# Statistics, weight parts and the next layer's first unit moved across the seams of a six-layer transformer kernel, and a sum of squares moved ahead of a product

## The chip, the core and the metric

The kernel runs on one core of a Trainium2 chip. Its engines are named as in the profile: PE (TensorE, matrix products and transposes), DVE (VectorE), ACT (ScalarE), POOL (GpSimd) and SP (SyncE, which issues the DMAs). The metric is the device time of one execution in microseconds (us).

## What is computed

The reference takes 64 sequences of 64 tokens with 128 features. It runs a cross-attention once, and then a stack of six layers with their own weights, cut here to what matters:

```
x = x + tanh(g) * cross_attention(layernorm(x), ctx)
y = layernorm(x)
for i in range(6):
    t = shift_tokens(y)                       # half of the features come from the token before
    q, k, v = split(t @ Wqkv[i])              # 128 -> 3 * 1024, 16 heads of 64
    q = rotate(l2norm(q) * q_scale[i]); k = rotate(l2norm(k) * k_scale[i])
    y = y + local_attention(q, k, v) @ Wo[i]  # window of 32, softmax
    t = shift_tokens(y)
    h = layernorm(t) * g[i] + b[i]
    a, gate = split(h @ W1[i] + b1[i])        # 128 -> 2 * 341
    y = y + (a * gelu(gate)) @ W2[i] + b2[i]
x = x + tanh(g2) * y
```

`rotate(u)` is `u * cos + rotate_half(u) * sin`, with scales. The first product is called direct here, the second crossed, since its halves change places.

## The kernel before

**Work.** The 4096 tokens lie in 32 tiles of 128 rows. In a layer's attention a tile gives two units (8 heads each), so there are 64 units; `run_steps` gives each engine 64 steps, four to a turn of a loop, with the last four written out. Every step works on several units at once: step s ends unit s, and starts units up to s+4. The feed-forward part goes by 8 groups of four tiles. All weights come into one buffer `wcur`; POOL splits them into a high and a low part (`wqkv_hi` and `wqkv_lo`, `w1_hi` and `w1_lo`), and each product is three matmuls (high by high, low by high, high by low), so that it is exact enough.

**Attention, one unit.** PE: `project` (L729) writes q and k into two PSUM banks `QB`. ACT squares them (`squares_q`, `squares_k`). POOL folds the squares (`fold_squares` L415), DVE sums them (`sum_squares` L1096), POOL takes the power -0.5 (`inverse_norms` L420). DVE meanwhile forms the crossed product (`rotated` L1070), the direct one (`direct` L1080, in place in PSUM) and their sum (`add_products` L1086); POOL multiplies the sum by the inverse norms (`normalise` L428, its result is `qk`). PE transposes it (`transpose_qk` L756), ACT evacuates, PE forms the scores, DVE takes the maximum off (`row_max`, `less_max`), ACT the exponential (`exps`), PE transposes (`transpose_p` L747) and multiplies by v, DVE divides, PE transposes and projects out (`heads_out` L798), DVE adds to the residual (`residual` L1105). Every second step PE also transposes the next input tile (`transpose_x` L724, from `xc`, which SP fills with shifted tokens).

**Feed-forward, one group.** DVE takes statistics (`stats_tokens` L1182), POOL the inverse deviation (`frs`, L461 and L463), DVE normalises (`norm_tokens` L1193), PE transposes (`transposed` L869), ACT evacuates twice (`evac_xn` L591), POOL forms the low part `fx_lo` (L466), PE multiplies by W1 (`hidden` L876, 18 matmuls into six banks), ACT applies gelu, DVE gates (`gate` L1202), PE multiplies by W2 (`project_out` L891) and DVE adds to the residual (`add_out` L1210), which raises `f_res`.

**What sets the order.** Nothing schedules: each engine runs its own list as written, and waits on semaphores that count up. `hold(engine, semaphore, value)` is such a wait with a count of its own. In the last four steps some work of the first group is slipped in by `waiting`, a table from the step's number to a function. The seam from attention to feed-forward is the end of `run_steps`; the seam from a layer to the next lies at the end of the outer loop `Fori(0, DEPTH)`, which each engine has. There POOL splits the next layer's weights in two pieces (L407, L409), `wait_ge(S("w_split"), ...)` on PE (L849) waits for the first of them, and `project(l, 0, 0, 0, QB, ...)` starts unit 0. DVE builds the rotation tables (`build_table` L1151) for the next layer at the end of each layer.

The order of DVE around a step's end is, in its own lines:

```
            def step(l, i, k, waiting):
                s, n = 4 * i + k, l * UNITS + 4 * i + k + 1
                if within(i, k, 2):
                    sum_squares(l, s + 2, k % 2)
                if within(i, k, 3):
                    direct(l, s + 3)
                residual(l, s, 2 * i + (k - 1) // 2, Y if within(i, k, 1) else YL)
                ...
                if within(i, k, 4):
                    rotated(l, s + 4, k % 2)
                if k in waiting:
                    waiting[k]()
```

## Time and profile before

| | |
|---|---|
| median of 3 runs | 3646.42 us (3644.69 to 3646.75) |
| the profiled execution's own time | 3643.78 us |
| its span (first to last instruction) | 3642.0 us |
| PE busy | 3339.8 us, 92% of the span |
| DVE busy | 3073.9 us, 84% |
| POOL busy | 2753.1 us, 76% |
| ACT busy | 1968.5 us, 54% |
| mean granted TensorE clock | 0.968 |
| DMA | 5.3% of 16 engines' span |

Busy shares are means over stages with different limits. The first 366 us are the cross-attention, which the change leaves alone; then come six layers of about 543 us each, of which some 60 us are the feed-forward groups. A line such as L629 is that of a helper (`mm`), so many matmuls share it and are told apart by their operands. Rows of the timeline are: start in us, duration in us, engine, line, operation, output<-input, shape, count, and in brackets the idle time before it with what ended it.

### The profile page before, as it was taken

What the parts mean: (1) busy time and instruction counts of PE and PEld (TensorE: products, weight loads), DVE (VectorE), ACT (ScalarE), POOL (GpSimd) and SP (SyncE); (2) the same over time, 40 slices, a digit from 0 to 9 for tenths busy, and PEclk for the clock granted to TensorE, in tenths of its full rate; (3) what the DMA queues carried; (4) which work ended last, traced back from release to release, by engine and by line L of the source; (5) the groups of instructions that cost most, each with busy time, mean ns of one, the idle gap of its engine ahead of it and who ended that gap; (6) DMA issues with size and microseconds to landing.
All of it is one profiled execution on the core that took longest, in us unless ns stands there. A gap on an engine that the chain in (4) does not pass through costs nothing.

```text
span 3642.0 us, 119989 instructions
## 1 busy us (share of the span) xinstructions
PE 3339.8 (92%) x45750; PEld 2755.4 (76%) x45750; DVE 3073.9 (84%) x4961; ACT 1968.5 (54%) x3751; POOL 2753.1 (76%) x1892
## 2 busy tenths in 40 slices
PE   4776899998899998899998999998999998999997
PEld 3565688887788887788887788887788887788876
DVE  4887799996899995899996899995999995999985
ACT  1333566554556664565564566654565664556653
POOL 2333888884888884888884888884888884988882
PEclk9777999999999999999999999999999999999999
DMA  1000000000000000000000000000000000000000
GB/s 40 8 7 28 12 12 10 8 9 27 13 11 10 8 9 27 13 10 11 7 9 28 15 8 10 7 9 28 15 8 10 7 9 29 15 7 10 10 7 27
DMA packets 147824, 50.15 MB, mean 14 GB/s; under 512 B 124828, under 2 KB 146208, under 8 KB 146976
## 3 DMA queue, kind: packets, MB, share of 16 engines
q1 hardware_dynamic: 147744, 48.93, 5.3%
q8 instruction: 69, 1.13, 0.1%
q14 instruction: 11, 0.09, 0.0%
HBM read 21.75 MB, written 2.10 MB: 7 GB/s over the span
## 4 chain that ended last, share of the span: by engine, by line
PE 63%; DVE 13%; ACT 12%; issue 7%; POOL 3%; DVEq 1%; SPq 0%; DMA 0%; POOLq 0%; ACTq 0%
PE banks L629 43%; PE banks L763 10%; PE banks L752 7%; DVE t L1093 6%; ACT prob L542 6%; ACT sq L538 5%; PE banks L683 1%; DVE x_l L1000 1%; PE banks L727 1%; DVE x_nm L987 1%; POOL wqkv_lo L409 1%; PE banks L873 1%; PE banks L726 1%; DVE banks L1084 0%; DVE xf L1109 0%
## 5 line engine op out<-in xcount | busy, mean ns | idle before, releaser
L425 POOL TENSOR_TENSOR rinv<-rinv,neghalf 128x16 f32<-128x16 f32 x384 | 1123.5, 2926 | 31.9
L534 ACT ACTIVATE sq<-banks 128x512 f32<-128x512 f32 x384 | 229.7, 598 | 975.8 <-PE banks L629 975.8
L435 POOL TENSOR_TENSOR qk<-t,rinv 128x1024 f32<-128x1024 f32 x384 | 731.4, 1905 | 30.1
L629 PE MATMUL banks<-wqkv_hi,xs_hi 128*128 128x512 f32 (+1 forms) x1536 | 595.5, 388 | 41.9 <-issue 13.8
L1078 DVE TENSOR_TENSOR t<-banks,tab 128x1024 f32<-128x1024 f32 x384 | 470.4, 1225 | 137.4 <-ACT sq L538 137.3
L629 PE MATMUL banks<-wqkv_lo,xs_hi 128*128 128x512 f32 (+1 forms) x1536 | 523.1, 341 | 0.0
L629 PE MATMUL banks<-wqkv_hi,xs_lo 128*128 128x512 f32 (+1 forms) x1536 | 522.6, 340 | 0.0
L417 POOL TENSOR_TENSOR sq<-sq 128x512 f32<-128x512 f32 x384 | 491.8, 1281 | 22.0 <-ACT sq L538 16.0
L1084 DVE TENSOR_TENSOR banks<-banks,tab 128x1024 f32<-128x1024 f32 x384 | 469.8, 1224 | 0.2
L1093 DVE TENSOR_TENSOR t<-banks,t 128x1024 f32<-128x1024 f32 x384 | 467.8, 1218 | 1.0
L763 PE MATMUL banks<-ident,qk 128*128 128x128 f32 x3072 | 436.5, 280 | 16.7 <-POOL qk L435 16.7
L547 ACT ACTIVATE qkT<-banks 128x512 f32<-128x512 f32 x768 | 424.8, 623 | 17.6 <-PE banks L763 17.4
L629 PE MATMUL banks<-wcur,oT 128*128 128x128 f32 x3120 | 413.6, 276 | 4.1 <-ACT oT L571 4.1
L763 PEld LDWEIGHTS banks<-ident,qk 128*128 128x128 f32 x3072 | 342.2, 141 | 61.2 <-POOL qk L435 18.3
L629 PEld LDWEIGHTS banks<-wcur,oT 128*128 128x128 f32 x3120 | 379.6, 192 | 5.7 <-ACT oT L571 5.5
L629 PEld LDWEIGHTS banks<-wqkv_hi,xs_hi 128*128 128x128 f32 x1536 | 292.2, 190 | 101.5 <-DVE t L1093 52.9
L629 PEld LDWEIGHTS banks<-wqkv_hi,xs_lo 128*128 128x128 f32 x1536 | 291.1, 190 | 35.9
L629 PEld LDWEIGHTS banks<-wqkv_lo,xs_hi 128*128 128x128 f32 x1536 | 293.2, 191 | 17.9
L752 PE MATMUL banks<-ident,prob 128*128 128x128 f32 x1536 | 252.6, 287 | 38.4 <-ACT prob L542 11.0
L629 PEld LDWEIGHTS banks<-qkT 64*64 64x64 f32 x12288 | 216.9, 135 | 85.6 <-issue 85.6
L1122 DVE TENSOR_TENSOR prob<-banks,negmax 128x512 f32<-128x512 f32 x384 | 265.6, 692 | 13.3
L1139 DVE TENSOR_TENSOR o<-banks,rl 128x512 f32<-128x512 f32 x384 | 265.6, 692 | 13.2
(122 smaller groups left out, 6288.6 us busy)
## 6 DMA issues: line engine op xcount, KB each, us to landing
wcur<-in_L_ffn_Wqkv_dram SPq DMA_DIRECT2D x6, 1536.0 KB, 6.5
xc<-xf SPq DMA_DIRECT2D x193, 32.0 KB
xc<-xf SPq DMA_DIRECT2D x386, 15.8 KB
wide<-xf SPq DMA_DIRECT2D x48, 128.0 KB
wide<-xf SPq DMA_DIRECT2D x96, 63.0 KB
wcur<-in_L_ffn_Wo_dram SPq DMA_DIRECT2D x6, 512.0 KB, 7.6
xr<-in_x_dram SPq DMA_DIRECT2D x4, 512.0 KB, 6.8
ctxs<-in_ctx_dram SPq DMA_DIRECT2D x32, 64.0 KB, 1.8
```

The costliest lines, as they stand in the source:

```text
L417: pool.tensor_tensor(sq[:, k, :, :, 0:DH // 2], sq[:, k, :, :, 0:DH // 2], sq[:, k, :, :, DH // 2:DH], ALU.add).then_inc(S("a_fold"), 1)
L425: pool.tensor_tensor(rinv[:, k, :, :], rinv[:, k, :, :], neghalf[:, :].rearrange("p (a b) -> p a b", a=2), ALU.pow).then_inc(S("a_rinv"), 1)
L435: pool.tensor_tensor(qk[:, k, :, :, :], t1[:, k, :, :, :], rinv[:, k, :, :].unsqueeze(3).to_broadcast([P, 2, HH, DH]), ALU.mult).then_inc( ...
L547: act.activation(qkT[:, a, :, :], TB[:, a, :].rearrange("p (r q) -> p r q", q=P), ACT.Copy).then_inc(S("a_qT" if a == 0 else "a_kT"), 1)
L629: return pe.matmul(dst, a, b, start=start, stop=stop, skip_group_check=True)
L752: m = pe.transpose(RB[:, 1, P * r:P * r + P], prob[:, r, :, :].rearrange("p h k -> p (h k)"), ident[:, :])
L763: m = pe.transpose(TB[:, a, P * r:P * r + P], qk[:, k, a, 2 * r:2 * r + 2, :].rearrange("p h d -> p (h d)"), ident[:, :])
L1078: dve.tensor_tensor(dst, pair[:, :, ::-1, :], by, ALU.mult).then_inc(S("a_prod"), 1)
L1084: dve.tensor_tensor(whole, whole, tab[:, 0:2, :, :].rearrange("p a h d -> p (a h d)"), ALU.mult).then_inc(S("a_direct"), 1)
L1093: dve.tensor_tensor(t1[:, k, :, :, :].rearrange("p a h d -> p (a h d)"), src.rearrange("p a n -> p (a n)"), t2[:, k, :, :, :].rearrange("p ...
L1122: dve.tensor_tensor(prob[:, :, :, :].rearrange("p r h k -> p h r k"), SC, negmax[:, :, :].unsqueeze(3).to_broadcast([P, 2, PAIRS, SEQ]), A ...
L1139: dve.tensor_tensor(o[:, :, :, :].rearrange("p r h d -> p h r d"), OUT[:, :, :, 0:DH], rl[:, :, :, :].to_broadcast([P, 2, PAIRS, DH]), ALU ...
```

## The change

It has six parts.

1. **Step order on DVE.** `sum_squares` of a unit stood at the start of the next step, behind the `rotated` of the unit after; it now stands at the end of the step, ahead of that `rotated`. `direct` now follows `rotated` at once.
2. **Statistics of the first two groups.** `stats_tokens(1)` and `norm_tokens(1)` move into the last two attention steps on DVE. On POOL the inverse deviation of group 0 stands ahead of the split of W1, and that of group 1 follows the low part of group 0. On PE `transposed(1)` stands ahead of the last `heads_out`. In DVE's loop over groups `norm_tokens` stands last instead of first.
3. **Weight parts.** The split of the next layer's Wqkv is cut into six parts of 512 columns, and each part stands in POOL's loop over groups, behind the low part of groups 2 to 7. For layer 0 the six parts run in a loop ahead of the layers.
4. **The next layer's first unit.** `transpose_x(l + 1, 0)` stands ahead of the last `hidden`, into the bank FX. `project` of unit 0 (`first_project`) stands between the last `hidden` and the last `project_out`, which writes a third bank (FYL, `banks[:, 2]`) instead of FY. ACT's `evac_x` and squares, DVE's `split_x` and `rotated` of unit 0 move along; DVE's last `add_out` stands behind that `rotated`. At the head of the outer loop PE now waits for `f_res` and goes on with the second tile.
5. **SP** loads attention weights in the last layer too (its own again), since the parts and the first unit are issued there too.
6. The last layer does the work of parts 3 and 4 as well, for a layer that does not exist; nothing reads its result.

The diff, cut to its core:

```
+W_PARTS = 3 * INNER // (HEADS // 2 * DH)
+        FYL = banks[:, 2, :]
...
@@ sync
-                if not last:
-                    hold(sp, S("a_y"), (l + 1) * OUTS)
-                    load_attn(l + 1)
+                hold(sp, S("a_y"), (l + 1) * OUTS)
+                load_attn(l if last else l + 1)
@@ gpsimd
+            def split_weights(l, c):
+                part = bass.ds(c * HH * DH, HH * DH)
+                pool.tensor_copy(wqkv_hi[:, part], wcur[:, part]).then_inc(S("w_hi"), 1)
+                hold(pool, S("w_hi"), l * W_PARTS + c + 1)
+                pool.tensor_tensor(wqkv_lo[:, part], wcur[:, part], wqkv_hi[:, part].bitcast(fp32),
+                                   ALU.subtract).then_inc(S("w_split"), 1)
+            hold(pool, wa_loaded, 16 * ATTN_DMAS)
+            with pool.Fori(0, W_PARTS) as c:
+                split_weights(0, c)
             with pool.Fori(0, DEPTH) as l:
-                hold(pool, wa_loaded, (l + 1) * 16 * ATTN_DMAS)
-                for n in range(2):
-                    part = slice(2 * INNER * n, 2 * INNER + INNER * n)
...
+                def split_next(c):
+                    hold(pool, wa_loaded, (l + 2) * 16 * ATTN_DMAS)
+                    split_weights(l + 1, c)
...
+                inverse_deviations(0)
                 hold(pool, wm_loaded, (l + 1) * 16 * MLP_DMAS)
                 pool.tensor_copy(w1_hi[:, :], wcur[:, C_W1:C_W2]).then_inc(S("w1_hi_ready"), 1)
...
+                low_part(0)
+                inverse_deviations(1)
+                low_part(1)
+                with pool.Fori(2, GROUPS) as g:
+                    inverse_deviations(g)
+                    low_part(g)
+                    split_next(g - 2)
@@ scalar
+                evac_x(l + 1, 0, 0, FX)
                 gelus(GROUPS - 1)
-                evac_x(l + 1, 0, 0)
+                squares_q(l + 1, 0, 0, first=True)
+                squares_k(l + 1, 0, 0)
@@ tensor
+            def first_project(l, res):
+                pe.wait_ge(wa_loaded, (l + 1) * 16 * ATTN_DMAS)
+                pe.wait_ge(S("w_split"), l * W_PARTS + 4)
+                project(l, 0, 0, 0, QB, res)
+            transpose_x(0, 0, FX)
+            first_project(0, 0)
             with pe.Fori(0, DEPTH) as l:
-                pe.wait_ge(wa_loaded, (l + 1) * 16 * ATTN_DMAS)
-                pe.wait_ge(S("w_split"), 2 * l + 1)
-                project(l, 0, 0, 0, QB, l * GROUPS)
+                pe.wait_ge(S("f_res"), l * GROUPS)
                 transpose_x(l, 1)
...
                 run_steps(pe, l, step, {2: (first_norm, first_hidden), 3: (second_hidden, None)})
+                transposed(1)
                 heads_out((l + 1) * UNITS, 1, YL)
                 hold(pe, S("a_oT"), (l + 1) * UNITS)
                 hidden(0, (2,))
-                transposed(1)
...
+                pe.wait_ge(S("f_xT"), (l + 1) * GROUPS)
+                transpose_x(l + 1, 0, FX)
                 hidden(GROUPS - 1)
-                project_out(GROUPS - 1, lambda: transpose_x(l + 1, 0))
+                first_project(l + 1, (l + 1) * GROUPS - 1)
+                project_out(GROUPS - 1, FYL)
@@ vector
             def step(l, i, k, waiting):
-                if within(i, k, 2):
-                    sum_squares(l, s + 2, k % 2)
...
+                if within(i, k, 3):
+                    sum_squares(l, s + 3, (k + 3) % 2)
                 if within(i, k, 4):
                     rotated(l, s + 4, k % 2)
...
-                run_steps(dve, l, step, {0: lambda: stats_tokens(0), 1: lambda: norm_tokens(0)})
+                run_steps(dve, l, step, {0: lambda: stats_tokens(0), 1: lambda: norm_tokens(0), 2: lambda: stats_tokens(1),
+                                         3: lambda: norm_tokens(1)})
                 hold(dve, wm_loaded, (l + 1) * 16 * MLP_DMAS)
                 residual(l, UNITS, TILES - 1, YL)
-                stats_tokens(1)
                 with dve.Fori(0, GROUPS - 2) as g:
-                    norm_tokens(g + 1)
                     gate(g)
                     stats_tokens(g + 2)
                     add_out(g)
-                norm_tokens(GROUPS - 1)
+                    norm_tokens(g + 2)
                 gate(GROUPS - 2)
                 add_out(GROUPS - 2)
+                split_x(l + 1, 0, 0, FX)
                 build_table(l + 1, 2, "tab_crossed")
                 gate(GROUPS - 1)
-                split_x(l + 1, 0, 0)
                 build_table(l + 1, 0, "tab_direct")
-                add_out(GROUPS - 1)
+                dve.wait_ge(S("tab_crossed"), l + 2)
+                rotated(l + 1, 0, 0)
+                add_out(GROUPS - 1, FYL)
```

Three places in the engines' lists show what stands next to what. A row names line, operation, output<-input and shape, and in brackets the semaphores that it waits for.

POOL, from the end of attention to the end of the outer loop (`rinv` and `qk` are the last unit's, `fve` and `frs` the inverse deviation, `w_hi` and `w_lo` are W1's halves, `fx_lo` the low part). Before:

```order
L435 TENSOR_TENSOR qk<-t,rinv 128x1024 [waits a_trk,a_sum,a_rinv]
L455 CAST w_hi<-wcur 128x682 [waits wm_loaded]
L457 TENSOR_TENSOR w_lo<-wcur,w_hi 128x682 [waits w1_hi_ready]
L461 TENSOR_SCALAR fve<-fmv 128x4 [waits f_var]
L463 TENSOR_TENSOR frs<-fve,neghalf 128x4 [waits f_eps]
L466 TENSOR_TENSOR fx_lo<-x_qm,fx_hi 128x512 [waits f_xT]
```

Now (the cast of a part is printed as COPY, as its address comes from a register):

```order
L442 TENSOR_TENSOR qk<-t,rinv 128x1024 [waits a_trk,a_sum,a_rinv]
L464 TENSOR_SCALAR fve<-fmv 128x4 [waits f_var]
L466 TENSOR_TENSOR frs<-fve,neghalf 128x4 [waits f_eps]
L475 CAST w_hi<-wcur 128x682 [waits wm_loaded]
L477 TENSOR_TENSOR w_lo<-wcur,w_hi 128x682 [waits w1_hi_ready]
L471 TENSOR_TENSOR fx_lo<-x_qm,fx_hi 128x512 [waits f_xT]
L407 ISA [waits wa_loaded]
L407 COPY wqkv_hi<-wcur 128x512
L409 REGISTER_ALU [waits w_hi]
L409 TENSOR_TENSOR wqkv_lo<-wcur,wqkv_hi 128x512
L481 COMPARE_AND_BRANCH
```

The first inverse deviation moved ahead of W1's split, and a part of the next layer's weights stands between a group's low part and the next group's inverse deviation, which is the head of the loop that the branch goes back to.

PE, the end of the outer loop behind the last `hidden` (`fhT` is the gated hidden layer, `xs_hi` and `xs_lo` the next tile's halves). Before:

```order
L629 MATMUL banks<-wcur,fhT 128x128 [waits f_h]
L725 ISA [waits f_h]
L726 MATMUL banks<-ident,xc 128x128 [waits xc_loaded]
L727 MATMUL banks<-ident,xc 128x64
L629 MATMUL banks<-wcur,fhT 128x128 x4
L847 COMPARE_AND_BRANCH
```

Now:

```order
L871 REGISTER_ALU [waits wa_loaded]
L649 MATMUL banks<-wqkv_hi,xs_hi 128x512 [waits a_xlo,a_xhi,w_split]
L649 MATMUL banks<-wqkv_lo,xs_hi 128x512
L649 MATMUL banks<-wqkv_hi,xs_lo 128x512 [waits a_xlo]
L649 MATMUL banks<-wqkv_hi,xs_hi 128x512 [waits f_res]
L922 ISA
L649 MATMUL banks<-wcur,fhT 128x128 [waits f_h]
L876 COMPARE_AND_BRANCH
```

The six matmuls of unit 0 stand ahead of the last product with W2 and of the branch back; the transposes of the tile left this place for one ahead of `hidden`.

DVE, in the loop over attention steps, from the end of one step into the next (`t` is the crossed product or the sum, `prob` the scores less their maximum). Before:

```order
L1122 TENSOR_TENSOR prob<-banks,negmax 128x2x4x64 [waits a_ptr,a_max]
L1078 TENSOR_TENSOR t<-banks,tab 128x1024 [waits a_sq_k,a_sq_q]
L1103 TENSOR_REDUCE ssq<-sq 128x16 [waits a_fold,a_floor]
L1084 TENSOR_TENSOR banks<-banks,tab 128x1024 [waits a_prod]
L1109 TENSOR_TENSOR xf<-xf,banks 128x128
L1093 TENSOR_TENSOR t<-banks,t 128x1024 [waits a_direct,a_qk]
```

Now:

```order
L1150 TENSOR_TENSOR prob<-banks,negmax 128x2x4x64 [waits a_ptr,a_max]
L1131 TENSOR_REDUCE ssq<-sq 128x16 [waits a_fold,a_floor]
L1106 TENSOR_TENSOR t<-banks,tab 128x1024 [waits a_sq_k,a_sq_q]
L1112 TENSOR_TENSOR banks<-banks,tab 128x1024 [waits a_prod]
L1137 TENSOR_TENSOR xf<-xf,banks 128x128
L1121 TENSOR_TENSOR t<-banks,t 128x1024 [waits a_direct,a_qk]
```

The sum of squares changed places with the crossed product; the rest of the step stands as it stood.

## Rows read from the trace of the kernel before

**Rows 1.** The page, part 4: the chain that ended last, shares by engine.
```profile
PE 63%; DVE 13%; ACT 12%; issue 7%; POOL 3%; DVEq 1%; SPq 0%; DMA 0%; POOLq 0%; ACTq 0%
```

**Rows 2.** The chain in order of time, two attention steps (start, us, what).
```profile
809.45 3.19 PE banks L629 x72
...
816.72 1.23 DVE t L1093
817.99 1.69 PE banks L629 x6
...
820.19 0.63 ACT prob L542
```

**Rows 3.** Waits over the whole run: us in total, times, longest.
```profile
POOL rinv L423 <- DVE ssq L1103: 233.0, 370, 1.5
...
DVE t L1078 <- ACT sq L538: 137.3, 369, 5.4
```

**Rows 4.** Timeline of DVE in a step without a tile's transposes.
```profile
816.51 0.29 DVE L1109 TENSOR_TENSOR xf<-xf,banks 128x128 f32 x1 [0.20 <-PE banks L629]
```

**Rows 5.** Timeline of POOL where attention ends.
```profile
834.37 0.75 POOL L455 CAST w_hi<-wcur 128x682 fp32r<-128x682 f32 x1
...
837.34 1.04 POOL L463 TENSOR_TENSOR frs<-fve,neghalf 128x4 f32<-128x4 f32 x1
```

**Rows 6.** Timeline of DVE at the same seam.
```profile
838.41 1.11 DVE L1198 TENSOR_SCALAR x_p<-wide,fmv,frs 128x128 f32<-128x128 f32 x4 [5.01 <-POOL frs L463]
...
851.58 0.86 DVE L1186 BATCH_NORM_STATS2 fst<-wide 128x6 f32<-128x128 f32 x4
...
854.68 1.11 DVE L1198 TENSOR_SCALAR x_p<-wide,fmv,frs 128x128 f32 x4 [1.70 <-POOL frs L463]
855.71 2.06 DVE L1207 SCALAR_TENSOR_TENSOR fhT<-banks,wcur,x_p 128x512 f32<-128x512 f32 x3
```

**Rows 7.** Timeline of PE: the transposes of groups 0, 1 and 2.
```profile
839.58 0.66 PE L873 MATMUL banks<-ident,x_p 128*128 128x128 f32 x4 [2.94 <-DVE x_p L1198]
...
855.85 1.12 PE L873 MATMUL banks<-ident,x_p 128*128 128x128 f32 x4 [3.13 <-DVE x_p L1198]
...
864.56 0.60 PE L873 MATMUL banks<-ident,x_p 128*128 128x128 f32 x4
```

**Rows 8.** Timeline of PE, the transposes of group 3.
```profile
872.10 0.60 PE L873 MATMUL banks<-ident,x_p 128*128 128x128 f32 x4
```

**Rows 9.** Timeline of POOL and of DVE in the loop over groups.
```profile
868.50 1.03 POOL L463 TENSOR_TENSOR frs<-fve,neghalf 128x4 f32<-128x4 f32 x1
...
874.49 1.28 POOL L466 TENSOR_TENSOR fx_lo<-x_qm,fx_hi 128x512 fp32r<-128x512 f32 x1 [4.96 <-ACT x_qm L596]
...
869.69 1.12 DVE L1198 TENSOR_SCALAR x_p<-wide,fmv,frs 128x128 f32 x4 [0.99 <-POOL frs L463]
```

**Rows 10.** The split's two lines, all calls: ns least/median/most, first and last start.
```profile
L407 POOL CAST wqkv_hi<-wcur x12: 1035/1908/2037, 366.1 to 3087.4; 128x2048 fp32r<-128x2048 f32 x6, 128x1024 fp32r<-128x1024 f32 x6
...
L409 POOL TENSOR_TENSOR wqkv_lo<-wcur,wqkv_hi x12: 2363/3442/5320, 368.1 to 3089.6; 128x2048 fp32r<-128x2048 f32 x6, 128x1024 fp32r<-128x1024 f32 x6
```

**Rows 11.** DVE's table, beside the split and in the last layer without it.
```profile
906.21 2.67 DVE L1153 TENSOR_TENSOR tab<-rot,scales 128x1024 f32<-128x1024 f32 x1
...
3623.17 1.22 DVE L1153 TENSOR_TENSOR tab<-rot,scales 128x1024 f32<-128x1024 f32 x1
```

**Rows 12.** Timeline of PE across the outer loop's branch, first and second time.
```profile
911.12 2.05 PE L629 MATMUL banks<-wcur,fhT 128*128 128x128 f32 x16
916.13 0.50 PE L629 MATMUL banks<-wqkv_hi,xs_hi 128*128 128x512 f32 x1 [2.97 <-issue]
...
1460.99 0.49 PE L629 MATMUL banks<-wqkv_hi,xs_hi 128*128 128x512 f32 x1 [2.53 <-issue]
```

**Rows 13.** Timeline of POOL, the fold of unit 1 in the second layer.
```profile
922.00 1.25 POOL L417 TENSOR_TENSOR sq<-sq 128x512 f32<-128x512 f32 x1 [1.34 <-ACT sq L538]
```

**Rows 14.** Timeline of PE, the first product of layer 0.
```profile
372.78 0.79 PE L629 MATMUL banks<-wqkv_hi,xs_hi 128*128 128x512 f32 x1 [2.48 <-POOL wqkv_lo L409]
```

More of the change, by code:

```diff
@@ L452, in _, with inverse_deviations @@
                     normalise(UNITS - 2 + k, k)
[L454 to L458 removed]
+                def inverse_deviations(g):
                     G = l * GROUPS + g
@@ L573, in step @@
                     evac_v(n + 2, k)
-            evac_x(0, 0, 0)
+            evac_x(0, 0, 0, FX)
+            squares_q(0, 0, 0, first=True)
+            squares_k(0, 0, 0)
             with act.Fori(0, DEPTH) as l:
-                squares_q(l, 0, 0, first=True)
-                squares_k(l, 0, 0)
                 evac_x(l, 1, 1)
@@ L740, in project @@
                         pe.wait_ge(S("f_res"), res)
+                    if n == 0 and res is not None:
+                        pe.wait_ge(S("a_xlo"), l * TILES + t + 1)
                     mm(dst[:, n, :], xs_hi[:, par, 0:P], part(wqkv_hi, n), stop=False)
@@ L889, in hidden, with project_out @@
                         m.then_inc(S("f_hid"), 1)
-                def project_out(g, meanwhile=None):
-                    pe.wait_ge(S("f_res"), l * GROUPS + g)
+                def project_out(g, dst=FY):
+                    if dst is FY:
+                        pe.wait_ge(S("f_res"), l * GROUPS + g)
                     for j, (_, hn) in enumerate(HJ):
                         pe.wait_ge(S("f_h"), (l * GROUPS + g) * 3 + j + 1)
-                        if j == 1 and meanwhile is not None:
-                            meanwhile()
                         rows = hn + 1 if j == 2 else hn
                         for t in range(GT):
-                            m = mm(FY[:, P * t:P * t + P], fhT[0:rows, j, P * t:P * t + P],
+                            m = mm(dst[:, P * t:P * t + P], fhT[0:rows, j, P * t:P * t + P],
                                    wcur[0:rows, C_W2 + DM * j:C_W2 + DM * (j + 1)], start=j == 0 and t == 0, stop=j == 2)
@@ L1178, in _ @@
                 less_max(one)
+                sum_squares(l, 2, 0)
                 rotated(l, 3, 1)
```

45 lines of the change are left out of this document (19 added, 26 removed).

## The prediction

> **What bounds the kernel now.** I read the chain that ended last first. PE carries 63% of it, DVE 13%, ACT 12%, POOL 3% [rows 1]. In time order two attention steps show two kinds of step [rows 2]. In one, PE works through (72 matmuls, 3.19). In the other PE hands over to DVE: the residual follows PE at once (idle 0.20) [rows 4], the sum of the products takes 1.23, and `project` (1.69) waits for it; then come squares and exponential on ACT. Neither kind has DVE's crossed product or POOL's inverse norms on the chain.
>
> I then read the waits that the first part touches: POOL waits 233.0 us in all for DVE's sum of squares, and DVE waits 137.3 for ACT's squares ahead of the crossed product [rows 3]. Both look large, but they are off the chain.
>
> Last I read the two seams. From attention to feed-forward DVE idles 5.01 for the inverse deviation of group 0 [rows 6], as POOL has W1's split (from 834.37) ahead of it, and computes it at 837.34 [rows 5]. PE stands still for 2.94 and 3.13 ahead of the transposes of groups 0 and 1 [rows 7]. From layer to layer PE idles 2.97 and 2.53 behind the branch [rows 12], with "issue" named, not a semaphore.
>
> The sum is made on the profiled execution, 3643.78 us, which lies 2.6 below the median of 3646.42. A measurement here can tell about 0.2%, 7.3 us, from no change.
>
> **1. Step order on DVE: 0.** No work is added or removed in the 370 steps. POOL gets the sum sooner, but its product then waits for what PE and ACT set. DVE's wait for the squares can shrink by the length of the sum, and as the direct product then follows the crossed one at once, its own short wait shows. Ends: 0.01 per step, ±4 us in all; I take 0, as the chain has none of it [rows 2, 3].
>
> **2. Statistics of groups 0 and 1: -7.0 per layer.** Group 0's inverse deviation no longer stands behind the split, so its norm ends near 835.7 and not 839.5. PE's last `heads_out` then limits the transposes: near 836.8 where they were at 839.58, so 2.8 of the idle 2.94 goes [rows 7], and the last steps with it. At the end of attention, statistics, a wait of 1.70 and the norm of group 1 stand ahead of the gates of group 0: from 851.58 to 855.71, 4.1 us [rows 6]. They move into two steps in which DVE idles now, so the gates follow the residual. 2.8 + 4.1 = 6.9; followed through W2 and the next `hidden`, the transposes of group 2 come near 857.4 for 864.56, which is 7.2. Norm 0 now runs beside W1's split; I take 0.2 off for that. Ends: -6.2, if the moved statistics push the last steps by 0.8 (one call of 0.86 [rows 6]), and -7.6, if also the group 1 transposes shorten from 1.12 to 0.60 [rows 7]. POOL's split of W1 ends later by the power's 1.0 and its addition, but the first product that needs it is held by the low part of group 0.
>
> By the Trainium skill (GPSIMD Engine Reference, section 8, Key points) GpSimd shares SBUF interfaces with VectorE, and contends with VectorE instructions in a two-port mode or with two SBUF inputs. By that rule norm 0 would stretch as the table does, 1.11 to about 2.4, and the sum would be near -10 instead of the figure below (1.3 less in six layers, of which I had taken 0.2). The table, 2.67 beside the split and 1.22 without [rows 11], agrees that sharing costs; whether a norm pays the same no run here shows yet.
>
> **3. Weight parts: +4.6 per layer.** The dependence goes round a loop: low part of a group, then on POOL addition and power of the next deviation (1.03) [rows 9], DVE's norm (1.12, which already waits 0.99 for the power) [rows 9], PE's transposes, ACT's evacuation, the next low part. From the transposes of group 3 (872.10) [rows 8] to the end of the low part (874.49 + 1.28 = 875.77) [rows 9] is 3.67; from the same end of the group before to the next transposes 2.65: addition and power 1.31, norm up to 1.28, wake-up 0.06. Together 6.32. PE's period is 872.10 - 864.56 = 7.54 [rows 7, 8], so 1.22 of POOL's time is free in a turn.
>
> A part is a cast and a subtraction of 512 columns. The cast: 682 columns take 0.75 [rows 5], 1,024 take 1.035 at the least [rows 10], so 0.62 by their slope. The subtraction has the low part's shape, 1.28 [rows 9]. With 0.18 between them and 0.08 of loop, a part costs D = 2.15. The period becomes 6.32 + 2.15 = 8.47, 0.92 longer. A part stands ahead of the deviations of groups 3 to 7, so five intervals: +4.6. Ends: D = 1.93 (half of 1,024 columns for either, 0.52 and 1.18) gives +3.5; D = 2.73 (half of the slow call, 1.02, and a quarter of 5.32 [rows 10], with 0.2 of loop) gives +7.5. I take 2.15, from rows of nearly the same shape. The sixth part, behind group 7, is hidden by that group's W1 product. DVE's gates and `add_out` are queued behind the later norm, but they are ready early and only move along.
>
> **4. Seam from layer to layer: -1.2, five times.** PE has the same work on either side of the branch, and I take the idle time behind the branch as a price of the jump, since it is there all five times, between 2.5 and 3.0, and is ascribed to issue [rows 12]. It now lies behind the last product with W2. What goes is the fold's wait for ACT (1.34 in the second layer) [rows 13], as unit 0's squares are taken ahead. `rotated` and the later `add_out` on DVE end before the gap does, so the wait for `f_res` is covered; if the jump were free, that cover is gone, and the add (0.7) with its semaphore would be seen. The split and the tables no longer stand side by side (2.67 and 1.22) [rows 11], off the path. Ends: 0 (PE's list is as long), and -2.5 (the whole smaller gap is filled).
>
> **5. First and last layer, SP: +3.7.** In layer 0 the first product came 372.78 - 366.1 = 6.7 after the split began [rows 10, 14]; now it waits for four parts, 4 x 2.15 = 8.6: +2.0. In the last layer the six matmuls of a unit nobody reads (1.69) [rows 2] stand ahead of the last product: +1.7. Ends for the two together: +1 to +5. SP issues one layer's weight loads more, at the end of the last layer, while it has nothing else queued but the tile that follows: 0.
>
> **Sum.** 6 x (-7.0 + 4.6) + 5 x (-1.2) + 3.7 = -16.7: 3627.1 for the profiled execution, 3630 against the median.
>
> **Rivals.**
>
> *The parts fit.* If a part cost no more than the free 1.22, the +27.6 falls away: 3602. Against it, the low part's shape alone takes 1.28 [rows 9]. Chance 0.08.
>
> *The branch costs nothing by itself.* If PE's idle time there was really a wait for the parts, it goes with the parts moved: 1.9 more at each of five seams, 3621. Against it, the row names issue [rows 12], where layer 0's first product names the split [rows 14]. Chance 0.10. The Trainium skill (Runtime: NRT & Kernel Launch, Instruction fetch mechanics) says that a taken branch whose target is outside the current two-page window stalls until the page is fetched; by that the gap stays, and 3630 stands. The trace agrees with a gap of 2.97 and 2.53 at the branch; that it is a fetch no row shows.
>
> *The swap pays in the loop.* If DVE bounds some steps unseen, its wait of 137.3 [rows 3] less the new wait behind the crossed product (0.11 in 370 steps) is the most to gain, 97 us. A more likely size is 0.2 in every second step, 37 us: 3593. Against it, the chain [rows 2]. Chance 0.05.
>
> *Slower: the parts run beside DVE's work.* DVE's add, gates and norms then share with the parts what the table shared with the split. If the cast stretches as the table did, 2.2 times [rows 11], to 1.36, the subtraction is 1.33, and the gaps come to 0.38, D is 3.07, the period 9.39, and a layer pays 9.25: 6 x (-7.0 + 9.25) - 6.0 + 3.7 = +11.2, 3658. It decides from D = 2.7, where parts and seams cancel. Against it: while a part runs DVE has only the add (one operand in PSUM) or idles; for it, the split's own spread, 2.36 to 5.32 [rows 10]. Chance 0.15, of which 0.05 end within 0.2%.
>
> **How the numbers follow.** The forecast case has the remaining 0.62, of which some 0.11 end within 0.2% (parts at their upper end and the first seam at its lower). Faster by over 0.2% (below 3639): 0.08 + 0.10 + 0.05 + 0.51 = 0.74, of which I move 0.03 to the other side for waits that I have not seen: 0.71. Within: 0.05 + 0.11 = 0.16. Slower (above 3653.7): 0.10 + 0.03 = 0.13. The range runs from 3600, which takes in the parts that fit, to 3655, the slower rival with a little less contention; the gain in the loop and the worse part of the slower rival are outside.
>
> **What would show it.** Right: transposes of group 0 earlier by 2.8, of group 1 by 8 to 9, of group 2 by 7 against the end of attention; a group period of 8.4 to 8.5 with DVE's norm waiting 2 to 3 for POOL's power; parts of 2.1 on POOL; an idle of 2.5 to 3.0 on PE behind the last product with W2; steps of the attention loop as long as they are; the first product of layer 0 about 2 later. Wrong: a period of 7.5 (the parts fit) or above 9 (contention), a branch gap under 1, or attention steps shorter or longer by more than 0.02 each, which would outweigh all the rest.

## The result and the profile after

The changed kernel takes **3614.49 us** (median of 4 runs, 3612.99 to 3617.60) against 3646.59 for the kernel before (4 runs): ratio **0.9913**, 95% interval 0.9898 to 0.9928, or 32 us less (26 to 37). Forecast were 3630 in a range from 3600 to 3655, so the time lies inside it, but the gain is about twice the 16.7 of the sum.

Part of the difference lies ahead of everything that was edited. In the profile after, the split of layer 0 starts at 362.6 and not at 366.1 [rows 10], although the cross-attention before it is the same code. From that start to the end of the span it is 3642.0 - 366.1 = 3275.9 before and 3613.2 - 362.6 = 3250.6 after: **25.3 less**. In the twelve profiles of the experiments the split starts between 359.9 and 365.7; an execution of this first stage varies by some 6 us. So below, beside the ratios, stands the length "from the split": the span less the start of the first split.

By stage, from the starts of POOL's products (`qk`) and low parts (`fx_lo`) in both traces, means over the layers in us:

| stretch | before | after | times | together | forecast |
|---|---|---|---|---|---|
| split to unit 0 of layer 0 | 17.8 | 19.5 | 1 | +1.7 | +2.0 |
| unit 0 to unit 63 | 448.5 | 447.7 | 6 | -4.6 | 0 |
| unit 63 to low part of group 2 | 35.5 | 29.3 | 6 | -37.2 | -42.0 |
| low part of group 2 to group 7 | 37.7 | 41.1 | 6 | +20.4 | +27.6 |
| low part of group 7 to the next unit 0 | 21.5 | 20.0 | 5 | -7.6 | -6.0 |
| low part of group 7 to the end | 20.3 | 22.2 | 1 | +1.9 | +1.7 |
| sum | | | | -25.4 | -16.7 |

**Chain and waits.** The chain that ended last, by engine:

```profile
PE 57%; ACT 15%; DVE 13%; issue 9%; POOL 4%; DVEq 1%; POOLq 0%; SPq 0%; ACTq 0%; DMA 0%
```

Waits over the whole run (engine, line, releaser: us in total, times, longest):

```profile
POOL sq L424 <- ACT sq L556: 286.1, 372, 6.1
...
DVE xf L1137 <- PE banks L649: 181.0, 379, 1.6
...
DVE x_p L1227 <- POOL frs L466: 94.8, 42, 3.0
...
DVE t L1106 <- ACT sq L556: 20.1, 12, 7.1
```

POOL's wait for the sum of squares, 233.0 [rows 3], is no longer in the list; instead POOL waits 286.1 for ACT's squares. DVE's wait ahead of the crossed product fell from 137.3 [rows 3] to 20.1, and its wait for PE ahead of the residual rose from 97.0 to 181.0. The idle time has moved to other instructions, and the steps are as long as they were: in the trace the 46 steps in the middle of a layer take 7.21 and 7.06 in turn before, 7.22 and 7.06 after.

**The seam to the feed-forward part.** Timeline of POOL at the end of the first layer's attention, the place of [rows 5]:

```profile
829.25 1.90 POOL L442 TENSOR_TENSOR qk<-t,rinv 128x1024 f32<-128x1024 f32 x1
...
831.55 1.04 POOL L466 TENSOR_TENSOR frs<-fve,neghalf 128x4 f32<-128x4 f32 x1
832.55 0.75 POOL L475 CAST w_hi<-wcur 128x682 fp32r<-128x682 f32 x1
833.49 1.64 POOL L477 TENSOR_TENSOR w_lo<-wcur,w_hi 128x682 fp32r<-128x682 f32 x1 [0.18 <-POOL w_hi L475]
```

DVE there, the norms of groups 0 and 1 and the first gates:

```profile
832.63 2.84 DVE L1227 TENSOR_SCALAR x_p<-wide,fmv,frs 128x128 f32<-128x128 f32 x4 [1.21 <-POOL frs L466]
...
844.66 1.11 DVE L1227 TENSOR_SCALAR x_p<-wide,fmv,frs 128x128 f32<-128x128 f32 x4
...
847.68 1.41 DVE L1236 SCALAR_TENSOR_TENSOR fhT<-banks,wcur,x_p 128x512 f32<-128x512 f32 x2
```

PE, the transposes of groups 0, 2, 3 and 4:

```profile
835.52 0.66 PE L899 MATMUL banks<-ident,x_p 128*128 128x128 f32 x4 [0.87 <-DVE x_p L1227]
...
856.16 0.60 PE L899 MATMUL banks<-ident,x_p 128*128 128x128 f32 x4
...
864.46 0.66 PE L899 MATMUL banks<-ident,x_p 128*128 128x128 f32 x4 [0.60 <-DVE x_p L1227]
...
872.68 0.66 PE L899 MATMUL banks<-ident,x_p 128*128 128x128 f32 x4 [0.44 <-DVE x_p L1227]
```

The inverse deviation now precedes W1's split, as meant. The gates begin at 847.68, where [rows 6] has 855.71, but 3.3 of that difference lie ahead of unit 63's product. Counted from the start of that product the gates gain 4.8 (18.4 for 23.2). The transposes of group 0 come only 0.8 earlier (6.3 for 7.1), and those of group 2 come 6.2 earlier on the mean of the layers (26.9 for 33.1). Norm 0 runs from 832.63 to 835.47, beside the whole of the split, and takes 2.84, where norm 1 takes 1.11. PE stands still 0.87 for it.

**The loop over groups.** POOL, one turn, and DVE's norm in it:

```profile
875.00 1.27 POOL L471 TENSOR_TENSOR fx_lo<-x_qm,fx_hi 128x512 fp32r<-128x512 f32 x1 [3.52 <-ACT x_qm L614]
876.22 0.61 POOL L407 CAST wqkv_hi<-wcur  x1
877.08 1.29 POOL L409 TENSOR_TENSOR wqkv_lo<-wcur,wqkv_hi  x1 [0.25 <-POOL wqkv_hi L407]
878.34 0.23 POOL L464 TENSOR_SCALAR fve<-fmv 128x4 f32<-128x4 f32 x1
```

```profile
879.72 1.12 DVE L1227 TENSOR_SCALAR x_p<-wide,fmv,frs 128x128 f32 x4 [2.58 <-POOL frs L466]
```

A part costs 878.34 - 876.22 = 2.12, and the period of the transposes is 872.68 - 864.46 = 8.22, with DVE waiting 2.58 for POOL where it waited 0.99 [rows 9].

**The branch between layers.** PE, first and second time:

```profile
906.87 2.84 PE L649 MATMUL banks<-wcur,fhT 128*128 128x128 f32 x24
911.63 0.32 PE L746 MATMUL banks<-ident,xc 128*128 128x128 f32 x1 [1.93 <-issue]
...
1449.10 0.32 PE L746 MATMUL banks<-ident,xc 128*128 128x128 f32 x1 [1.59 <-DVE xf L1242]
...
1450.19 0.63 PE L649 MATMUL banks<-wqkv_lo,xs_hi 128*128 128x512 f32 x1
```

The idle time is still there, 1.59 to 1.93 at the five branches, down from 2.5 to 3.0 [rows 12]. After the second one a matmul takes 0.63 and not 0.39: the granted clock is 0.72 in the 6 us behind that idle time, a mean over its two levels (1.2 and 2.4 GHz), and 1.00 in the 3 us ahead. Behind the first and the fifth these matmuls keep 0.39, so the lower clock follows some of the branches only.

The branch itself stands in the trace too, as an instruction of PE's queue (`PEldq`). A row gives the least, median and longest time in ns. The outer loop before, the outer loop now, and the loop over attention steps (before):

```profile
L847 PEldq COMPARE_BRANCH  x6: 67/3842/4113, 911.6 to 3628.6; - x6
...
L876 PEldq COMPARE_BRANCH  x6: 76/3484/3713, 907.6 to 3598.9; - x6
...
L1244 PEldq COMPARE_BRANCH  x90: 76/208/243, 419.3 to 3534.5; - x90
```

The sixth branch of the outer loop is not taken and lasts 0.07 to 0.08. The five taken ones last 3.67 to 4.11 before and 3.38 to 3.71 now. The first one of now runs from 907.64 to 911.36, and PE works until 909.71 on products that were queued ahead of it; the rest is the idle time. In each of the five of now a transfer of the kind "instruction" begins 0.95 to 1.09 behind the start of the branch. It moves 16 KB in 0.93 to 1.27, and the longer it takes, the longer is the branch. The DMA view from 907.64 to 911.36 has one transfer (queue, kind: transfers, MB, share of 16 engines' time):

```profile
q8 instruction: 1, 0.02, 2.1%
```

### The profile page after: what moved, and what is told of

It is laid out like the page before. It is cut to its first block, busy times and chain, and to the rows that moved or that the text cites. A ratio compares the mean times of both kernels' runs of the same rounds, so it can differ in the third digit from the quotient of the medians.

```text
span 3613.2 us, 120006 instructions
## 1 busy us (share of the span) xinstructions
PE 3330.2 (92%) x45756; PEld 2744.2 (76%) x45756; DVE 3073.7 (85%) x4962; ACT 1975.1 (55%) x3753; POOL 2762.8 (76%) x1952
## 4 chain that ended last, share of the span: by engine, by line
PE 57%; ACT 15%; DVE 13%; issue 9%; POOL 4%; DVEq 1%; POOLq 0%; SPq 0%; ACTq 0%; DMA 0%
PE banks L649 36%; PE banks L785 10%; PE banks L774 7%; DVE t L1121 6%; ACT prob L560 6%; ACT sq L556 5%; ACT sq L552 2%; PE banks L703 1%; DVE x_l L1028 1%; PE banks L747 1%; POOL frs L466 1%; DVE x_p L1227 1%; DVE x_nm L1015 1%; ACT x_qm L614 1%; PE banks L899 1%
## 5 line engine op out<-in xcount | busy, mean ns | idle before, releaser
L424 POOL TENSOR_TENSOR sq<-sq 128x512 f32<-128x512 f32 x384 | 493.8, 1286 | 286.1 <-ACT sq L556 286.1
L1106 DVE TENSOR_TENSOR t<-banks,tab 128x1024 f32<-128x1024 f32 x385 | 467.9, 1215 | 20.1 <-ACT sq L556 20.1
L785 PE MATMUL banks<-ident,qk 128*128 128x128 f32 x3072 | 441.9, 282 | 23.2 <-POOL qk L442 23.2
```

What stands on the lines that cost most here:

```text
L424: pool.tensor_tensor(sq[:, k, :, :, 0:DH // 2], sq[:, k, :, :, 0:DH // 2], sq[:, k, :, :, DH // 2:DH], ALU.add).then_inc(S("a_fold"), 1)
L785: m = pe.transpose(TB[:, a, P * r:P * r + P], qk[:, k, a, 2 * r:2 * r + 2, :].rearrange("p h d -> p (h d)"), ident[:, :])
L1106: dve.tensor_tensor(dst, pair[:, :, ::-1, :], by, ALU.mult).then_inc(S("a_prod"), 1)
```

## The experiments

Three groups of four, each group timed with five rounds against the kernel before (3646.42, 3640.44 and 3642.13 in the three). All times below are compared through the ratio, and single profiles through the length from the split (after: 3250.6). Such a length varies: kernels with the same code there differ by up to 0.8 in the stretch from unit 0 to unit 63, which counts six times, and as much at the seam between layers, which counts five times. So a difference of some 4 to 5 us between two lengths shows nothing by itself.

| kernel | ratio to before, 95% interval | from the split, us |
|---|---|---|
| the change | 0.9913 (0.9898 to 0.9928) | 3250.6 |
| old step order | 0.9931 (0.9918 to 0.9945) | 3258.9 |
| no parts | 0.9848 (0.9834 to 0.9862) | 3226.4 |
| W1 behind the norm | 0.9884 (0.9868 to 0.9900) | 3244.3 |
| statistics and order alone | 0.9867 (0.9851 to 0.9883) | 3236.6 |
| part ahead of the low part | 0.9930 (0.9916 to 0.9943) | 3252.4 |
| part behind the norm | 0.9924 (0.9910 to 0.9938) | 3248.7 |
| wait behind unit 1 | 0.9924 (0.9911 to 0.9938) | 3246.8 |
| all three | 0.9915 (0.9901 to 0.9928) | 3244.7 |
| parts from group 3 | 0.9836 (0.9823 to 0.9850) | 3219.6 |
| statistics, order, W1 | 0.9849 (0.9835 to 0.9862) | 3225.1 |
| order alone | 0.9964 (0.9950 to 0.9978) | 3266.8 |
| no jump | 0.9874 (0.9859 to 0.9889) | 3233.3 |

### The old step order in the changed kernel

```diff
-                if within(i, k, 3):
-                    sum_squares(l, s + 3, (k + 3) % 2)
+                if within(i, k, 2):
+                    sum_squares(l, s + 2, k % 2)
                 if within(i, k, 3):
                     direct(l, s + 3)
```

> The changed kernel with the sum of squares back at the start of the next step on DVE, all else kept. Theory (the loop is bound by PE and its hand-overs, and the new order helps only where the loop ends): the steps of the attention loop stay at 7.22 and 7.06 in turn, and the last unit's product on POOL comes 0.6 later in each of six layers: +3.5, some 3618. Rival (DVE bounds steps of the loop, and the new order hid that): 0.1 or more in each of 370 steps, 3650 or above.

Measured: ratio 0.9931, 3258.9 from the split, 8.3 more than the change; the intervals of the two ratios overlap. The middle steps stay at 7.22 and 7.06: the rival falls. POOL's last two units, this kernel:

```profile
827.14 1.90 POOL L442 TENSOR_TENSOR qk<-t,rinv 128x1024 f32<-128x1024 f32 x1
830.57 0.25 POOL L430 TENSOR_SCALAR rinv<-ssq 128x16 f32<-128x16 f32 x1 [1.53 <-DVE ssq L1131]
...
833.91 1.91 POOL L442 TENSOR_TENSOR qk<-t,rinv 128x1024 f32<-128x1024 f32 x1
```

They lie 6.77 apart, where with the new order they lie 6.17 apart: the last sum of squares no longer stands behind the statistics of group 0. That is 0.6 in each layer. The first four steps of a layer are 1.1 longer here as well (28.4 for 27.4), which I had not expected. They lie behind the branch, where lengths vary by some tenths from layer to layer; the means are 27.8 and 28.4 in the two kernels with the old order and 27.0 to 27.6 in the twelve with the new one. So some of the 1.1 is the order's, and how much is open.

### The new step order alone

```diff
 # in the kernel before
+                if within(i, k, 3):
+                    sum_squares(l, s + 3, (k + 3) % 2)
                 if within(i, k, 4):
                     rotated(l, s + 4, k % 2)
```

> The kernel before with the new order of the sum of squares alone. Theory: the steps in the middle of the loop stay at 7.21 and 7.06, the last unit's product comes 0.6 earlier, and the first units 0.3 to 1.1 earlier, in six layers: 5 to 10 less than before. Rival 1 (nothing but the loop counts): 0. Rival 2 (DVE bounds steps): 37 or more less.

Measured: ratio 0.9964, 3266.8 from the split, 9.1 less than before, and the ratio's interval lies below 1. The middle steps are 7.21 and 7.06; the last interval falls from 6.77 to 6.17, the first four steps by 0.6, and the rest is at the seams. The theory holds; rival 1, on which my forecast of 0 rested, falls, and so does rival 2.

### No weight parts

```diff
                     low_part(g)
-                    split_next(g - 2)
```

> The changed kernel without the weight parts in POOL's loop over groups: the weights of layers 1 to 5 are never split, and each layer multiplies by the halves of the first. Theory (a part lengthens the loop from low part to low part): the period of groups 2 to 7 falls from 8.22 to 7.54, 0.68 x 5 x 6 = 20 less, some 3594. Rival (the order of norm and gates on DVE made the period, not the part): the period stays at 8.2 and the time at 3614.

PE's two waits for the split are adapted. The kernel leaves out the split of the weights of layers 1 to 5, so its result is not that of the reference.

Measured: ratio 0.9848, 24.2 less from the split. The period is 7.54, so a part of 2.12 costs a turn 0.68: the parts cost 20.4 of those 24.2, in the groups 2 to 7. The remaining 4 are spread over the other stretches, and no more than single profiles differ by.

### The split of W1 behind the norm of group 0

```diff
                 inverse_deviations(0)
+                hold(pool, S("f_xn"), l * GROUPS + 1)
                 hold(pool, wm_loaded, (l + 1) * 16 * MLP_DMAS)
```

> The changed kernel with one more wait on POOL: the split of W1 begins when DVE's norm of group 0 is done. Theory (norm 0 takes 2.84 instead of 1.11 because it shares with W1's split, and PE waits 0.87 for it): norm 0 takes 1.1, the transposes of group 0 start 0.87 earlier, 6 x 0.87 = 5 less, some 3609. Rival (the split, ending some 1.2 later, now holds the first product with W1): the transposes come earlier but that product doesn't, 3614 or above.

DVE and POOL in this kernel:

```profile
831.49 1.11 DVE L1228 TENSOR_SCALAR x_p<-wide,fmv,frs 128x128 f32<-128x128 f32 x4 [1.21 <-POOL frs L466]
```

```profile
832.97 0.75 POOL L476 CAST w_hi<-wcur 128x682 fp32r<-128x682 f32 x1 [1.52 <-DVE x_p L1228]
```

The norm takes 1.11, and the stretch from unit 63 to the low part of group 0 falls from 8.60 to 7.51: 1.09 in six layers, 6.5; from the split it is 6.3 less. The intervals of the two ratios overlap, so the time alone would not tell; the norm's row does, and so does the stretch. The sharing cost a little more than the 0.87 that PE waited in one place.

### Statistics and order alone

```diff
 # in the kernel before: the new step order, and of the change only
+                inverse_deviations(0)
                 hold(pool, wm_loaded, (l + 1) * 16 * MLP_DMAS)
...
+                transposed(1)
                 heads_out((l + 1) * UNITS, 1, YL)
...
-                stats_tokens(1)
...
+                    norm_tokens(g + 2)
```

> The kernel before with only the new step order and the moved statistics of groups 0 and 1; split and first unit stay at the head of the outer loop. Theory (the seam from attention to feed-forward gives 6.2 a layer and the end of the loop 0.55, and parts and first unit together cost more than they give): 6 x 6.75 = 40 less than before, some 3606, below the whole change. Rival (the parts and the first unit give the larger share): between 3614 and 3646, above the whole change.

Measured: ratio 0.9867, 14.0 less from the split than the whole change. So the parts and the moved first unit together cost more than they give. The period of the groups is 7.54, and the seam between layers 21.9 (before 21.5, the change 20.0).

### Parts ahead of the low part

```diff
                     inverse_deviations(g)
+                    split_next(g - 2)
                     low_part(g)
-                    split_next(g - 2)
```

> The changed kernel with each weight part ahead of its group's low part instead of behind it, where POOL idles 3.5 in a turn for ACT. Theory (the part is paid only because the next inverse deviation is queued behind it): the period falls from 8.22 to 7.5 to 7.8; the part then runs beside DVE's norm, which stretches from 1.1 to up to 2.8, and what of that is over the free 1.4 in a turn stays: 3594 to 3604. Rival (a part costs the turn its 2.1 wherever it stands): 8.2, 3614.

Measured: ratio 0.9930, nothing gained. DVE's norms in it, groups 3 and 4:

```profile
863.90 2.40 DVE L1227 TENSOR_SCALAR x_p<-wide,fmv,frs 128x128 f32 x4 [3.94 <-POOL frs L466]
...
874.19 2.43 DVE L1227 TENSOR_SCALAR x_p<-wide,fmv,frs 128x128 f32 x4 [0.87 <-POOL frs L466]
```

The norm stretches as expected, from 1.12 to 2.4. From group 4 on the turns are short again (7.5 to 7.6), but those of groups 2 and 3 take 10.2 and 9.0 from low part to low part. The next run shows why.

### Parts behind the norm

```diff
                     inverse_deviations(g)
+                    hold(pool, S("f_xn"), l * GROUPS + g + 1)
+                    split_next(g - 2)
                     low_part(g)
-                    split_next(g - 2)
```

> As the run with the part ahead of the low part, but POOL waits for the group's norm on DVE before it begins the part. Theory: norm keeps 1.1, the part fits into POOL's idle time (3.8 between norm and the next low part, for 2.1), the period is 7.54: some 3594. Rival (the gates behind the norm share with the part as the norm would): gates stretch from 0.75, the period stays above 7.8, 3602 or above.

Measured: ratio 0.9924, again nothing. POOL and PE in the turn of group 2:

```profile
859.27 0.61 POOL L407 CAST wqkv_hi<-wcur  x1 [5.89 <-DMA wcur<-in_L_ffn_Wo_dram]
```

```profile
862.67 0.50 PE L650 MATMUL banks<-fx_lo,w_hi 128*128 128x512 f32 x1 [2.98 <-POOL fx_lo L471]
```

The first part waits 5.89 for the next layer's weights to land. In the changed kernel the first part begins at 859.78, behind the low part, and has nothing to wait for; ahead of it, PE waits 2.98 for the low part, and then works at a granted clock of 0.76 for 7 us. The turns of groups 2 and 3 take 10.2 and 8.6, all later ones 7.54, and the gates keep 0.75 beside the parts. So neither of the two theories foresaw the result: the place is right, the first turn is too early.

### PE's wait behind unit 1

```diff
-        FYL = banks[:, 2, :]
+        FYL = banks[:, 3, :]
...
-                pe.wait_ge(S("f_res"), l * GROUPS)
                 transpose_x(l, 1)
                 project(l, 0, 0, 1, RB)
+                pe.wait_ge(S("f_res"), l * GROUPS)
```

> The changed kernel with PE's wait for the last addition (f_res) behind the product of unit 1 instead of at the head of the outer loop; the last product with W2 writes the fourth bank instead of the third for that. Theory (the idle time on PE of 1.6 to 1.9 at the branch is the jump itself): PE's transposes start as late as they did, 1.6 to 1.9 behind the last product, and the time stays at 3614. Rival (PE waits for the addition, 0.7, and takes 0.9 to 1.2 behind it to start): the idle time falls to about 1.0, five times 0.7, some 3611.

Timeline of PE at the first branch:

```profile
909.47 2.84 PE L649 MATMUL banks<-wcur,fhT 128*128 128x128 f32 x24
913.87 0.32 PE L746 MATMUL banks<-ident,xc 128*128 128x128 f32 x1 [1.57 <-issue]
```

The idle time is 1.44 to 1.66 at the five branches, where it was 1.59 to 1.93: 0.24 less on the mean, and 1.5 stays without the wait. Of the 0.24, 0.16 comes from this, that the taken branches themselves are shorter here (3.39 for 3.55), so at most 0.1 was the wait. The ratio, 0.9924, can't be told from the change's.

### No jump

```diff
-            with pe.Fori(0, DEPTH) as l:
+            for l in range(DEPTH):
```

> The changed kernel with PE's outer loop written out six times, so that PE has no branch between layers, and with the wait for the last addition behind the product of unit 1, as in the run with that alone. Theory (PE's idle time of 1.4 to 1.7 there is the jump): it falls below 0.5, five times 1.1, some 5 less than with the wait moved alone. Rival (PE pays it for the first instructions of a layer, jump or not): it stays at 1.4 or more, the time unchanged, or the longer list of instructions costs more.

PE at the end of the first layer (the last product with W2, and the transposes of the next):

```profile
904.80 1.73 PE L649 MATMUL banks<-wcur,fhT 128*128 128x128 f32 x14
906.37 0.27 PE L746 MATMUL banks<-ident,xc 128*128 128x128 f32 x1
```

The idle time is gone, and the seam between layers is 17.46 in all five, against 19.4 to 20.6 in the change. From the split it is 13.5 less than with the wait moved alone, 10.6 of it at the five seams, more than the expected 5. Of the 10.6, 8.4 is the idle time: 7.6 that is seen, and 0.16 at each seam, as without a gap a matmul begins 0.16 before the end of the one ahead. Most of the other 2.2 is the clock: with the wait moved alone, matmuls behind the third and the fifth branch took up to 0.63, where here none at the seam takes more than 0.40. The clock falls without a jump too, some 14 us further on and once in each of these five layers (matmuls of 0.63 at 919, 1455, 1990, 2524 and 3059). The ratio is 0.9874, for 0.9924 with the wait moved alone.

### All three, and then the parts from group 3

```diff
 # all three: part behind the norm, W1's split behind norm 0, PE's wait behind unit 1
```

> The changed kernel with three edits at once: parts behind the norm and ahead of the low part, W1's split behind the norm of group 0, PE's wait for the last addition behind the product of unit 1. Theory: the gains add, 20 + 5 + 0 to 3, some 3587 to 3590. Rival (they share one slack, or a part held back by the norm delays the next layer's first product): 3594 or above.

Measured: ratio 0.9915. The gains don't add, but not for the rival's reasons: the stall of group 2 is in this kernel too (turns of 10.2 and 9.3), and eats what the parts and W1's split would give. The last kernel of this line keeps the wait for the weights out of the turn of group 2; W1's split stays behind norm 0, and PE's wait is where the change has it:

```diff
+                inverse_deviations(2)
+                low_part(2)
-                with pool.Fori(2, GROUPS) as g:
+                with pool.Fori(3, GROUPS) as g:
                     inverse_deviations(g)
+                    hold(pool, S("f_xn"), l * GROUPS + g + 1)
+                    split_next(g - 3)
                     low_part(g)
-                    split_next(g - 2)
+                split_next(W_PARTS - 1)
```

> The changed kernel with the first five weight parts in the turns of groups 3 to 7, behind the group's norm and ahead of its low part, the sixth behind the last low part, and W1's split behind the norm of group 0. Theory (a part is free in POOL's idle time once its weights have landed; group 2 was too early for that): all periods 7.54 and no stall in group 2, 20 less than the whole change, and 6 less for W1's split: a ratio to before of 0.984, some 59 less than before. Rival (the fourth part now comes too late for the next layer's first product, or the gates share with the parts): a wait for the low half of the weights ahead of that product, or periods above 7.7; 0.987 or above, no better than statistics and order alone.

Measured: **3582.56 us, ratio 0.9836**, 31.0 less from the split than the change: the fastest kernel of the study. POOL in one turn, and the transposes of PE:

```profile
866.58 1.04 POOL L466 TENSOR_TENSOR frs<-fve,neghalf 128x4 f32<-128x4 f32 x1
869.23 0.61 POOL L407 CAST wqkv_hi<-wcur  x1 [1.61 <-DVE x_p L1232]
870.09 1.27 POOL L409 TENSOR_TENSOR wqkv_lo<-wcur,wqkv_hi  x1 [0.25 <-POOL wqkv_hi L407]
872.57 1.28 POOL L471 TENSOR_TENSOR fx_lo<-x_qm,fx_hi 128x512 fp32r<-128x512 f32 x1 [1.20 <-ACT x_qm L619]
```

```profile
862.64 0.60 PE L904 MATMUL banks<-ident,x_p 128*128 128x128 f32 x4
870.18 0.60 PE L904 MATMUL banks<-ident,x_p 128*128 128x128 f32 x4
```

The period is 7.54, with 1.20 of POOL's time still free behind the part. The same kernel with PE's loop written out as well was not tried.

### Statistics, order and W1, without parts and first unit

```diff
 # in the kernel with statistics and order alone
                 inverse_deviations(0)
+                hold(pool, S("f_xn"), l * GROUPS + 1)
```

> The kernel before with the new step order, the moved statistics, and W1's split behind the norm of group 0; no parts, no moved first unit. Theory (the seam's terms add, and the moved first unit is worth 1.9 at five seams less 3.6 at the two ends): 6.5 better than without the wait for the norm, 0.985, and some 6 slower than the kernel with the parts in POOL's idle time. Rival (the moved first unit gives nothing): the same time as that one.

Measured: ratio 0.9849, 5.5 slower from the split than the kernel with the parts in POOL's idle time. The ratios' intervals overlap; the times of the two kernels hardly do (3585.9 to 3588.5 against 3580.1 to 3586.1), and the stages agree with the theory: 21.0 at a seam between layers against 19.4, five times, less what the two ends cost. So of the 60 us that the fastest kernel gains, the order, the statistics and W1's split behind the norm give all but some 5.

## Why the prediction came out as it did

**Right in place and sign, but for the step order:** the first seam gives most, the parts take half of it back, the seam between layers gives a little, the ends cost 3.6 (forecast 3.7). The sum is short by 8.7 of the 25.4 that lie behind the first split. Its two largest misses have opposite signs: the first seam gave 4.8 less than the sum had, the parts cost 7.2 less. That they nearly cancel is luck. Term by term:

**Step order, 0: wrong, -5 to -9.** The step reads "0 ... as the chain has none of it". For the steps in the middle that held to 0.01. But the chain that I read was that of two middle steps [rows 2]. A step's order also decides what stands ahead of what where the loop ends: the last sum of squares stood behind the statistics, and cost 0.6 a layer. The chain of before has it there, some 8 us behind the steps that I read:

```profile
827.02 0.87 DVE fst L1186 x4
...
828.36 0.64 DVE ssq L1103
...
829.19 0.25 POOL rinv L423
```

The order alone measured 9.1 from the split, the undone order 8.3, and the stretch from unit 0 to unit 63 in the table 4.6.

**Seam to feed-forward, -7.0: measured -6.2.** Its two halves came out otherwise. The low part of group 0 gained 0.9 against unit 63 (8.6 for 9.5) and not 2.8; from there to the low part of group 2 the gain is 5.3 (20.7 for 26.0) and not 4.1. In the first half norm 0 beside W1's split was mis-sized: I took 0.2, and it was 1.1, as the run with the split behind the norm shows. Another 0.6 of that half lies ahead of unit 63, where the step order has it. The Trainium skill (GPSIMD Engine Reference, section 8, Key points) has GpSimd contend with VectorE instructions in a two-port mode or with two SBUF inputs. The trace agrees that sharing costs: norms of 2.84 beside the split and of 2.40 beside a part, for 1.11 alone; the gates, with one input in PSUM, keep 0.75. The case that the prediction worked out by that rule from the table's rows, and set aside for a smaller price, had the better number (1.3).

**Parts, +4.6 a layer: measured +3.4.** The part itself was right, 2.12 for 2.15. What was off is the rest of the loop: I summed it to 6.32 from a turn in which PE set the pace; when the loop itself set it, it took 8.22 - 2.12 = 6.10. Five times 0.22 is most of the difference. The pieces as they now are: 3.59 from the transposes to the end of the low part, where the sum had 3.67, and 2.56 from the end of the part to the next transposes, where it had 2.65; the norm in that takes 1.12 [rows 9], and the sum had 1.28. In such a sum every piece read from a turn with slack can hold some of the slack.

**Seam between layers, -1.2: measured -1.5, near by luck.** That the gap is the branch is shown: a taken one lasts 3.4 to 4.1, 1.5 of idle time stays with no wait behind it, and none is left without a branch. But the forecast left the idle time as it was, and it fell by 1.0 on the mean (1.76 for 2.77). So all else at this seam gave only 0.5. The wait of POOL's fold for ACT, which was to go, grew (5.18 in the second layer for the 1.34 of [rows 13]), because POOL now waits there for unit 1.

What shortened the idle time stands in the trace. PE has 2.07 of queued products to work on when it takes up the branch, 1.52 before, and the taken branches are 0.36 shorter (3.55 for 3.91). The wait for the weights' split has no part in it: in the trace of before the piece that PE waits for had ended at 913.30, and PE left the branch at 915.76. So the rival of a free branch falls. The Trainium skill (Runtime: NRT & Kernel Launch, Instruction fetch mechanics) says that a taken branch to a target outside the current window waits for a fetch; the trace agrees in that an instruction transfer falls into each of the five taken branches, and that the straight list has no gap. For which engine the transfer is, its row does not say. Why the branch is longer before than now is open.

**The other rivals.** The parts did not fit where they were put, and did where POOL idles. DVE's gates and additions did not stretch beside the parts (0.75 and 0.69 at most), so the slower rival falls; its price fits norms (2.40 to 2.43 beside a part), which the change kept away from the parts but not from W1's split.

**Left open.** The first stage was shorter by 3.5 in the profile after, and in eleven of the twelve others by 1.6 to 6.2, than in the one profile of before. Of the 3.5, 1.6 is the first wait for a DMA (21.8 before, 20.2 after); the rest has no explanation here.

## What to carry to other kernels

Work that is moved into an engine's idle time is free only if it stands at the idle time in that engine's own list: the same parts of 2.1 us cost 20 us behind the low part, and nothing visible between the norm and the low part, once their weights had landed. When a loop's order is changed, read its first and last turns apart from the middle ones. And look at what a moved instruction now runs beside, not only at what it waits for.

## What was not expected of the hardware

The branch at the end of PE's outer loop lasts 3.4 to 4.1 us when it is taken, where that of the loop over attention steps has a median of 0.21; PE hides 1.5 to 2.1 us of it behind products that are queued already. Behind some of these branches the granted clock then fell, and matmuls took 0.63 instead of 0.39. Writing the loop out gave 10.6 us at five seams, 8.4 of it idle time.

A norm of four instructions beside a cast and a subtraction on POOL took 2.4 to 2.84 instead of 1.11, while three instructions with an input in PSUM kept their 0.75. One by one, the first and the third instruction of the norm of 2.84 end at 833.39 and 835.21, 0.08 behind the ends of POOL's cast (833.31) and subtraction (835.13), and the other two take 0.34. So the time was lost in two instructions, each of which ended only when POOL's did.
